# Packing two head groups' weighted values into one tile in two attentions, with VectorE turning and inverting the softmax sums

**Profile.** One profiled execution on the slowest core, in us unless ns is written; L12 is line 12 of the kernel. 1 busy time (PEld: TensorE's weight loads), 2 busy tenths in 40 slices (PEclk: granted clock), 3 DMA queues, 4 the chain that ended last, 5 costly groups with the idle time before them and its releaser, 6 DMA issues. The chain is left out here.

```text
span 2269.0 us, 38262 instructions
## 1 busy us (share of the span) xinstructions
PE 2081.7 (92%) x12243; PEld 1640.3 (72%) x12280; DVE 1428.1 (63%) x2937; ACT 1128.8 (50%) x1606; POOL 664.3 (29%) x654
## 2 busy tenths in 40 slices
PE   4898989689999996889999979999999999999997
PEld 2565655455555554778888868888998889988887
DVE  8666656256656662767556636666677676776774
ACT  4665666446566652232222225445655456554554
POOL 3564454423232313346778400000001000000001
PEclk8999999789999997999999989999999999999998
DMA  2352535300000003832745869989999899998963
GB/s 101 122 164 93 164 111 166 118 19 29 1 28 0 0 1 111 234 118 90 220 147 162 263 237 420 361 343 373 373 376 363 345 370 376 375 366 344 369 251 112
DMA packets 160117, 465.97 MB, mean 205 GB/s; under 512 B 23779, under 2 KB 94178, under 8 KB 130736
## 3 DMA queue, kind: packets, MB, share of 16 engines
q1 hardware_dynamic: 153040, 457.95, 54.1%
q0 software_dynamic: 7008, 7.18, 1.7%
HBM read 379.65 MB, written 87.56 MB: 206 GB/s over the span
## 5 line engine op out<-in xcount | busy, mean ns | idle before, releaser
L1851 PE MATMUL psum<-k_w,k_basis_h 128*128 128x256 f32 (+1 forms) x3040 | 638.4, 308 | 17.3 <-DVE k_basis_l L1928 16.9
L1851 PEld LDWEIGHTS psum<-k_w,k_basis_h 128*128 128x128 f32 x3040 | 494.6, 192 | 51.0 <-DVE k_basis_l L1928 20.1
L1851 PE MATMUL psum<-k_w,k_basis_l 128*128 128x256 f32 (+1 forms) x1520 | 464.5, 306 | 0.0
L1820 ACT ACTIVATE k_square<-k_a,marks 128x1024 f32<-128x1024 f32 x152 | 173.7, 1143 | 389.7 <-DVE k_a L1947 299.1
L1798 POOL DMA_INDIRECT out<-k_Y,k_token x38 | 67.0, 1762 | 912.3 <-DVE k_Y L1995 826.9
L1851 PEld LDWEIGHTS psum<-k_w,k_basis_l 128*128 128x128 f32 x1520 | 291.9, 192 | 12.3
L1928 DVE SCALAR_TENSOR_TENSOR k_basis_l<-k_square,k_basis_h 128x1024 fp32r<-128x1024 f32 x228 | 279.6, 1226 | 7.8
L813 DVE CUSTOM_DVE_ANT_0 psum<-psum,x_mask_bias 128x512 f32<-128x512 f32 x256 | 176.2, 703 | 127.2 <-PE psum L574 122.4
L1823 ACT ACTIVATE k_square<-k_square 128x1024 f32<-128x1024 f32 x228 | 241.9, 1061 | 7.2
L816 DVE TENSOR_REDUCE s_neg_max<-psum 128x1 f32<-128x512 f32 x256 | 167.9, 686 | 95.4 <-PE psum L574 95.3
L1557 ACT ACTIVATE m_hidden<-psum,m_b 128x512 f32<-128x512 f32 x128 | 88.0, 688 | 277.5 <-PE psum L1499 264.3
(11 more groups left out here) (306 smaller groups left out, 4010.2 us busy)
## 6 DMA issues: line engine op xcount, KB each, us to landing
k_w<-w_split SPq DMA_DIRECT2D x152, 1024.0 KB, 8.1
first_w<-w_split SPq DMA_DIRECT2D x38, 2048.0 KB, 7.9
k_w<-w_split SPq DMA_DIRECT2D x38, 2048.0 KB, 10.3
c_raw<-in_kan_sl_W SPq DMA_DIRECT2D x128, 256.0 KB, 3.8
w_split<-c_high SPq DMA_DIRECT2D x128, 256.0 KB, 2.5
w_split<-c_low SPq DMA_DIRECT2D x128, 256.0 KB, 3.0
listed<-d_blank SPq DMA_DIRECT2D x1, 8712.0 KB, 33.0
first_taken<-listed SPq DMA_DIRECT2D x19, 264.0 KB, 2.8
```

The costliest lines, as they stand in the source:

```text
L1820: ins = act.activation(s, a1[:], ACT.Tanh, bias=const["grid"][:, u:u + 1])
L1851: ins = pe.matmul(o, x[:, r, q, at], w[:, part, q, :], start=(first and q == 0 and i == 0 and opens), stop=(last and q == 3 and i == 2), s ...
```

**Old kernel.**

- time, median of 3 runs: 2264.91 us (2263.91 to 2266.12)
- profiled execution: 2270.82 us, span 2269.0 us
- busy over the span: PE 92%, PEld 72%, DVE 63%, ACT 50%, POOL 29%
- first attention and its start, 60 to 505 us: PE 388.3, DVE 258.2, ACT 264.2, POOL 221.8 us; granted clock 0.93
- second attention, 505 to 872 us: PE 350.1, DVE 211.0, ACT 224.5, POOL 95.1 us; granted clock 1.00

**Computes.**

```python
scores = jnp.einsum('bhqd,bhkd->bhqk', q, k) / SCALING      # 4 x 16 heads x 512 x 512
att = jax.nn.softmax(scores, axis=-1)                       # cross: scores of masked keys are -1e9
out = jnp.einsum('bhal,bhlv->bhav', att, v)
out = jnp.transpose(out, (0, 2, 1, 3)).reshape(b, n, d)
out = out @ w_proj + b_proj
x = x + ...                                                 # residual; layer norms in front
```

**Modification.** In V, an even head group keeps its values in columns 0 to 15 of a head's 32 and its ones in column 16; an odd group now has its ones in column 0 and its values in columns 16 to 31. So an even and an odd group fill one tile: one has values where the other has its sums. ScalarE takes the even group twice, masked by each half; VectorE adds the masked odd group to either copy, which gives `packed` (values of both) and `sums` (sums of both). VectorE then transposes `sums` in blocks of 32 x 32, inverts two columns of each block, transposes the inverses back, spread over 16 rows each, and multiplies. The items SUM and R are gone. The split by GpSimd and the output products are done once per pair of groups, with weights that are no longer padded.

```diff
@@ -105,9 +106,6 @@
                 put(at_k, "KD", ahead, GP * group + i)
                 put(at_q, "QD", ahead, GP * group + i, late=(g == 2 and i == 0))
-        if not first:
-            put(2, "SUM", -1 if g == 0 else 0, (g - 1) % HG, late=True)
-            put(4, "R", -1 if g == 0 else 0, (g - 1) % HG)
         if not (last and g == HG - 1):
@@ -144,7 +142,7 @@
     prologue += [("M", 0, 0)]
     count = lambda units: sum(len(early + late) for early, late in units)
-    END = [("SUM", 0, HG - 1), ("R", 0, HG - 1), ("OUT", 0, 0), ("OUT", 0, 1)]
+    END = [("OUT", 0, 0), ("OUT", 0, 1)]
     IN_FIRST = len(prologue) + count(items(0, first=True))
@@ -177,8 +175,9 @@
         probsT = sb("probsT", [P, 2, 4, S])
         OT = sb("OT", [P, 2, S])
-        inv_sums, inv_rows = sb("inv_sums", [P, TT, 4]), sb("inv_rows", [P, TT, 4, PAD])
-        OT_h, OT_l = sb("OT_h", [P, HG, S], F32R), sb("OT_l", [P, HG, S], F32R)
+        packed, sums, turned = sb("packed", [P, S]), sb("sums", [P, S]), sb("turned", [P, S])
+        inv_sums = sb("inv_sums", [P, S // PAD, 2])
+        OT_h, OT_l = sb("OT_h", [P, GPAIRS, S], F32R), sb("OT_l", [P, GPAIRS, S], F32R)
 
@@ -319,8 +319,9 @@
 
         def clear(pool):
+            even, odd = (V[:].rearrange("p t (a o j) d -> p (t a) o j d", o=2, j=4)[:, :, o] for o in range(2))
             for n, (at, value) in enumerate(((max_cols[:].bitcast(F32), 0.0), (V[:], 0.0),
-                                             (V[:, :, :, HD:HD + 1], 1.0))):
+                                             (even[:, :, :, HD:HD + 1], 1.0), (odd[:, :, :, 0:1], 1.0))):
                 pool.memset(at, value).then_inc(cleared, 1)
@@ -408,22 +409,21 @@
                     at = V_next[:].rearrange("p t (h d) -> p t h d", h=H)
                     pool.sem_inc(const["pool_waited"], 1)
-                    pool.tensor_copy(V[:, :, 4 * g:4 * g + 4, 0:HD], at[:, :, 4 * g:4 * g + 4, :]).then_inc(v_placed, 1)
+                    pool.tensor_copy(V[:, :, 4 * g:4 * g + 4, g % 2 * HD:(g % 2 + 1) * HD], at[:, :, 4 * g:4 * g + 4, :]).then_inc(v_placed, 1)
 
                 def convert_mask(b, t):
                     pool.sem_inc(const["pool_waited"], 1)
                     pool.tensor_scalar(mask_bias[:, t, :], mask[:, t, :], 0.0, MASKED,
                                        ALU.is_equal, ALU.mult).then_inc(mask_ready, 1)
 
-                def split_weighted(b, g, n):
-
-                    at = b * (2 * HG) + 2 * g + 2
-                    o = OT[:, g % 2, :]
-                    wait_read(pool, n)
+                def split_weighted(b, pair):
+
+                    at = b * (2 * GPAIRS) + 2 * pair + 2
+                    pool.wait_ge(normed, b * GPAIRS + pair + 1)
                     pool.sem_inc(const["pool_waited"], 1)
-                    pool.tensor_scalar(OT_h[:, g, :], o, 1.0, 0.0, ALU.mult, ALU.add).then_inc(norm_step, 1)
+                    pool.tensor_scalar(OT_h[:, pair, :], packed[:], 1.0, 0.0, ALU.mult, ALU.add).then_inc(norm_step, 1)
                     pool.wait_ge(norm_step, at + 1)
-                    pool.tensor_tensor(OT_l[:, g, :], o, OT_h[:, g, :].bitcast(F32), ALU.subtract).then_inc(norm_step, 1)
+                    pool.tensor_tensor(OT_l[:, pair, :], packed[:], OT_h[:, pair, :].bitcast(F32), ALU.subtract).then_inc(norm_step, 1)
 
@@ -468,24 +469,25 @@
                             add_residual(b + 1)
                         if u == 5 and g == 3 and not last:
+                            wait_read(pool, values)
                             for v in range(3):
                                 pool.wait_ge(av_ready, b * NT + 4 * v + 4)
                                 place_values(b + 1, v)
                         if u == 5 and g == 0 and not first:
                             pool.wait_ge(av_ready, b * NT)
                             place_values(b, 3)
+                        if u == 4 and g % 2 == 0 and not first:
+                            split_weighted(b - 1 if g == 0 else b, (g // 2 - 1) % GPAIRS)
                         for item in early + late:
-                            if item[0] == "R":
-                                split_weighted(b + item[1], item[2], n)
-                            elif item[0] in ("T", "K", "Q"):
+                            if item[0] in ("T", "K", "Q"):
                                 low_part(item, b + 1, n)
                             n = next_item(n)
                         if not cross and u in SPLIT_AT:
                             split.cut(pool, b, len(SPLIT_AT) * g + SPLIT_AT.index(u))
 
                 n = sections(pool, prepare, step)
-                split_weighted(B - 1, HG - 1, next_item(n))
-                pool.wait_ge(norm_step, 2 * HG * B + 2)
+                split_weighted(B - 1, GPAIRS - 1)
+                pool.wait_ge(norm_step, 2 * GPAIRS * B + 2)
 
@@ -543,23 +545,12 @@
                             ins = pe.matmul(out[:, t * P:(t + 1) * P], max_cols[:, t, :], ident_r,
                                             start=True, stop=True)
-                    elif kind == "SUM":
-                        pe.wait_ge(o_out, b * HG + i + 1)
-                        for t in range(TT):
-                            ins = pe.matmul(out[:, 4 * t:4 * t + 4], OT[:, i % 2, t * P:(t + 1) * P],
-                                            const["pick_sums"], start=True, stop=True)
-                    elif kind == "R":
-                        for back in (1, 2):
-                            wait_read(pe, (n[0], n[1] - back))
-                        for t in range(TT):
-                            ins = pe.matmul(out[:, t * P:(t + 1) * P], inv_rows[:, t].rearrange("p j d -> p (j d)"),
-                                            ident, start=True, stop=True)
                     elif kind == "OUT":
-                        pe.wait_ge(norm_step, b * (2 * HG) + 2 * HG + 2)
+                        pe.wait_ge(norm_step, b * (2 * GPAIRS) + 2 * GPAIRS + 2)
                         for t in (2 * i, 2 * i + 1):
                             at = slice(t * P, (t + 1) * P)
-                            terms = [(OT_h[:, g, at], w[:, g, :]) for g in range(HG) for w in (wo_h, wo_l)]
-                            terms += [(OT_l[:, g, at], wo_h[:, g, :]) for g in range(HG)]
+                            terms = [(OT_h[:, g, at], w[:, g, :]) for g in range(GPAIRS) for w in (wo_h, wo_l)]
+                            terms += [(OT_l[:, g, at], wo_h[:, g, :]) for g in range(GPAIRS)]
                             for j, (lhsT, rhs) in enumerate(terms):
@@ -593,8 +584,10 @@
                     if t == 0:
                         pe.wait_ge(v_placed, b * HG + g + 1)
-                        if not (isinstance(b, int) and b == 0 and g == 0):
-                            pe.wait_ge(o_out, b * HG + g)
+                        if g % 2:
+                            pe.wait_ge(even_out, b * GPAIRS + g // 2 + 1)
+                        elif not (isinstance(b, int) and b == 0 and g == 0):
+                            pe.wait_ge(odd_out, b * GPAIRS + g // 2)
                     for j in range(4):
@@ -710,11 +703,13 @@
                                        ACT.Exp).then_inc(probs_ready, 1)
 
-                def take_weighted(b, g):
+                def take_even(b, g):
                     act.wait_ge(av_ready, b * NT + TT * g + TT)
-                    if not (isinstance(b, int) and b == 0 and g < 2):
-                        act.wait_ge(norm_step, b * (2 * HG) + 2 * g)
-                    act.copy(OT[:, g % 2, :], psum[:, O_BANK, :]).then_inc(o_out, 1)
+                    if not (isinstance(b, int) and b == 0 and g == 0):
+                        act.wait_ge(odd_out, b * GPAIRS + g // 2)
+                    for half in range(2):
+                        ins = act.activation(OT[:, half, :], psum[:, O_BANK, :], ACT.Copy, scale=const["halves"][:, half:half + 1])
+                    ins.then_inc(even_out, 1)
 
@@ -738,21 +733,20 @@
                             n = next_item(n)
                         exponentials(b, g, u)
-                        if u == 1 and not first:
-                            take_weighted(b - 1 if g == 0 else b, (g - 1) % HG)
+                        if u == 1 and g % 2:
+                            take_even(b, g - 1)
                         for item in late:
                             read_item(item, b, n)
                             n = next_item(n)
 
                 sections(act, prepare, step)
-                take_weighted(B - 1, HG - 1)
 
             @block.vector
             def _(dve):
                 def read_item(item, b, n):
                     kind, ahead, i = item
                     b = b + ahead
-                    if kind not in ("V", "MT", "SUM", "R", "OUT"):
+                    if kind not in ("V", "MT", "OUT"):
                         return
@@ -767,13 +761,6 @@
                     elif kind == "MT":
                         ins = dve.tensor_copy(mask_biasT[:, i, :], src[:, 0:S // 2].bitcast(BF16))
```

(86 more changed lines are left out.)

**Effect.** Faster: a run takes 1.4% less time than it did.

The changed kernel takes 2233.64 us (2230.73 to 2236.02, four runs) against 2264.74 us: a ratio of 0.9861, 95% interval 0.9844 to 0.9879, or 31 us less. The profiled execution has a span of 2234.1 us against 2269.0.

What follows compares the result with a forecast made beforehand. TensorE was taken to bound both attentions (busy 350.1 of 367 us in the second). Removing 91.5 us of its products, less 32 us charged for VectorE's passes, gave about -59 us: 2206 us, range 2180 to 2238.

Steps and rivals of the forecast that it cites:

- ceiling: TensorE, both attentions: the removed sums', spreading and output products are worth about their full issue time, 91.5 us.
- charge of 32 us for VectorE: VectorE, units 1 and 3 of every second group: passes hold scores back, 2 us per pair, 16 pairs.
- the upper end: Top of the range, 2238 us: VectorE blocks the scores for all 3.9 us of each pair, about 2236 us.
- VectorE absorbing all of it: VectorE's waits for scores take in all its new passes, so nothing is charged: 2174 us.
- the sums' and of the spreading item: TensorE: products removed, 1.09 us each, once for each of 32 head groups, 69.8 us together.
- The output products: TensorE: from 48 to 24 per batch element, 2.7 us for each of eight elements, 21.7 us.
- the rival in which slow transposes end the gain: VectorE: a transpose takes four times 0.68 us, 32 add 65 us before the scores, 2271 us; slower 0.05.

**Why the forecast had the direction right and the size at nearly twice.**

The prediction was 2206 us, 59 us less, from a ceiling of 91.5 us of TensorE's products and a charge of 32 us for VectorE; measured were 2233.6 us, 31 us less. The time lies inside the range of 2180 to 2238 us, but that is luck in part: the upper end stood for the full ceiling less all 3.9 us of VectorE's passes in each pair of groups (2236), and neither came. The chances of 0.91 for faster and 0.04 for the same were too sure, since a difference of 1.4% counts as the same wherever the line is drawn at 2%. (For VectorE absorbing all of it the sum gives 2173 us, where the prediction has 2174; nothing hangs on it.)

**The step that failed is the ceiling: that work taken from an engine busy 350 of 367 us is worth about its full issue time.** With nearly all of VectorE's new work left out, the changed kernel took 2204.8 us against 2262.0, 57 us less, and TensorE's part is at most that, since VectorE then had less to do than before the change. Two things were wrong.

The ceiling was too high in itself. It took the row of weight loads of the sums' and of the spreading item, 1.09 us, for the item's cost. With one product instead of four in each, the row was 0.42 us: three products cost 0.67 us, so the four cost 0.89 us, the two items 57 us in all instead of 69.8, and the ceiling was 79 us.

And TensorE's issue time was not the only pace. In units 0 to 5 a score product needs the maximum of the score two before it, and from a score's start to the start of the score two further that loop takes 1.50 us, 0.69 us to the maximum's start and 0.81 us to its end and back. In places the sums' and spreading products stood where TensorE would have waited for this loop. They hid it, so that the visible waits for maxima were 5 us in an attention, and taking the products away bared it: the waits grew to 18 and 20 us, in the second attention from 16 places to 44. The direct measure: with one product instead of four in these two items of the kernel before, 43 us of issue time went, and the kernel became 23 us faster. And the kernel before gained 20 us from halving the columns of the maxima on VectorE, at unchanged TensorE work, twice its 10 us of visible waits for maxima.

**The output products were sized right.** They stand in units 6 and 7, where no maxima are taken; an output item with the wait behind it fell from 3.96 to 2.66 us, by 1.30 us where 1.36 us were taken, 16 times: 21 us. If 23 of 43 us is also the share of the 57 us of the other two items that comes through, an estimate, these bring 31 us and the sum is 52 us, which fits the bound of 57 us.

**VectorE's passes were sized right, and their cost nearly so.** The transposes, which no row before the change priced, took 0.70 us each, and a pair 4.0 us against 3.9 us forecast; the rival in which slow transposes end the gain did not come. Leaving out all but the packing pass was worth 26 us where 32 us were charged. The cost is made by the place: three more passes of the same width in unit 1, ahead of score maxima, cost 50 us, and in unit 7 of the same groups nothing that the times can tell (ratios to the kernel before of 1.0082 and 0.9868, the change alone 0.9861). In the second attention's group 2, with the packing in unit 1 and the normalising in unit 3, all that the lighter TensorE brought was given back: 26.7 us before, 26.6 after, and 25.9 without sums and normalising.

**The main cause of the measured 31 us**, then: of 79 us taken from TensorE, forecast as 91.5, at most 57 came through, since in the units from which most of them were taken the next score often had to wait for the loop of score and maximum instead; and about 26 were given back by VectorE's passes, some 21 of them where the passes are queued ahead of the maxima of that same loop and some 6 behind the rounds, where the last pair is scaled by itself. With maxima over half the columns, which relieves both, the same change was worth 58 us. What stays open is how much of the 57 us is VectorE's relief, and how the remaining loss splits between this loop and that of ScalarE's exponentials, whose visible waits were small (8.4 us in the first attention after the change, 5.2 before); no run here varied them.

**What to carry to other kernels.**

An engine that shows 95% busy may be filling another loop's waits: before you price the removal of its work, look in each place at what the next instruction needs, and whether that would have been there sooner. Take the length of each loop of product, reduction and product from its rows, and count in full only what lies in stretches where no such loop turns. Price an item by how far it moves what follows, not by the length of its row. Work that goes to a half-idle engine can cost nothing or more than its own time, by its place in that engine's queue: put it behind the last result that the busy engine waits for.

**What the runs showed of the hardware.**

A product of two tiles in SBUF takes VectorE 685 ns at the median in the second attention, and 1097 ns in the first, where GpSimd is busy for 160 of 330 us instead of 80 of 360 (three such products added to the changed kernel behind the packing of every second group). The Trainium skill, "GPSIMD Engine Reference", section "1. Specifications", has GpSimd's SBUF interfaces shared with VectorE, with contention for VectorE instructions that have two inputs in SBUF; the trace agrees, with these two medians. The DMA share differs between the attentions too, 0.41 against 0.03, but it isn't the cause: with the three products put into unit 7, one set in the first attention took 1.88 us at a DMA share of 0.92 and with GpSimd nearly idle, and another 4.14 us without any DMA traffic and with GpSimd busy (the products, then the stretches around them: length; busy us and instructions of PE, PEld, DVE, ACT and POOL, which is GpSimd; granted clock; DMA share; GB/s):

```profile
166.25 1.88 DVE L877 TENSOR_TENSOR s_spare<-select 128x512 f32<-128x512 f32 x3
...
121.31 4.14 DVE L877 TENSOR_TENSOR s_spare<-select 128x512 f32<-128x512 f32 x3
...
166.20:168.20 2.00, 2.00 (x16) 1.48 (x12) 1.93 (x4) 1.27 (x3) 0.43 (x1) 1.00 0.92 274
...
121.30:125.40 4.10, 3.67 (x21) 2.05 (x20) 4.10 (x5) 3.70 (x7) 3.91 (x4) 1.00 0.00 0
```

The change's own pass of that kind suffers little, 741 ns on the mean in the first attention against 686 in the second.

A wait of TensorE of 2.8 us was followed by a stretch with the granted clock at 0.66, so the stall cost more than its length: the row of the score product behind it is 0.79 us long, that of the one before it 0.50. The Trainium skill, "TensorE: Matmul & The Clock Gate", section "What's actually happening", says that the clock has two levels and falls back to the lower one when the engine idles; the trace agrees, with 1.00 in the 5 us before and 0.66 in the 5 us behind the wait.

With the extra passes in the program, in either place, VectorE also stood for up to 2.7 us in front of the first maximum of group 1 in the second attention, waiting for nothing that the profile shows (6.1 us in all with the passes in unit 1 and 5.7 us in unit 7, against 0.8 in the changed kernel). It is where the loop over batch elements turns, and with the passes in unit 7 the two groups that it fell into took 3.6 to 3.7 us longer than in the changed kernel. No run here tells the cause; the two kernels share it, so their difference stands.
